# Border entries spread two to a turn, and a batch's table columns read ahead of the wait for its sums

## Chip, cores and metric

The kernel runs on one core of a Trainium2 chip. The metric is the device time in microseconds (us) of one launch; lower is better. PE, DVE (VectorE), ACT (ScalarE), POOL (GpSimd) and SP (SyncE) are the engines' names in the profile.

## What is computed

Three message passing layers over a graph of N = 12,500 nodes and E = 400,000 edges, which are sorted by `dst`. In layers 0 and 1 each edge gets its own small matrix from an edge network, the features of its `dst` node are multiplied by it, and the message is averaged into its `src` node. Cut to what matters:

```python
w = relu(edge_attr @ w1 + b1) @ w2 + b2              # per edge
msg = concat([einsum('ei,eij->ej', x[dst], wa), einsum('ei,eij,ec->ejc', x[dst], wb, sh1)])
out = segment_sum(msg, src) / max(count, 1)          # layer 0; layer 1 is alike
```

Layer 2 gathers by `src`, multiplies by a relation's matrix and sums into `dst`. The change touches layers 0 and 1 alone.

## The kernel before

**Order of work.** Edges are taken in groups of GE = 640 (5 tiles of 128), U = 5 groups a turn, 125 turns. The edges lie by `dst`, but the sum goes to `src`, so `conv_pass` (layers 0 and 1) works in two parts that overlap. The first part makes the messages and POOL scatters each message row to its place in a table in HBM (`sorted0`, `sorted1`) that is ordered by chunk (CHUNKS = 5 chunks of CT = 25 turns) and, within a chunk, by `src` bucket (HALF = 49 buckets). The second part reads groups of 640 rows of that table back, makes a 0/1 matrix on DVE and ACT (`which`), multiplies on PE (one-hot times rows), and adds the result on DVE to one column of a table of sums in SBUF (`sums`).

**Entries.** A group of 640 table rows mostly lies in one bucket, so each group has one main entry; where a bucket begins inside a group, a border entry reads that group again for the new bucket. A chunk has CG = 125 main entries and FIX = 50 places for border entries (49 used): 175 entries, V = 7 for each of its 25 turns, and 875 in all for a layer. Three small tables in SBUF, `entry_row`, `entry_col` and `entry_code`, say for each entry which table row it starts at, which bucket column of `sums` it goes to, and which code it matches. Before the change they list a chunk's 125 main entries first and its border entries after them. The tables are filled on DVE ahead of layer 0, in a chain in which each instruction waits for the one before (lines 565 to 593).

**Batches.** The seven entries of a turn are taken in five batches, `TAKEN = ((0, 1), (2,), (3, 4), (5,), (6,))`: two batches are pairs and three are singles. SP's `load_sorted` (L1154 on) reads each entry's row from `entry_row` into a register (`value_load`, L1163) and issues the load of 640 rows (L1164). ACT's `relative` (L1366) and DVE's `find_which` (L1490) make the 0/1 matrix; PE's `sum_into` (L1290) multiplies and raises `block_sums`. DVE's `add_from` (L1499 on) waits for `block_sums`, reads the column number from `entry_col` (L1503), waits for the addition before (`entries_added`), adds (L1506), and after the batch waits for its own last addition and raises `block_added` (L1509), which frees PE's bank.

**Stages.** The reading back lags by OFFSET = CT + 3 = 28 turns, because a chunk must be complete in HBM. So each of the two layers has 28 turns with the first part alone, 97 turns with both (here called **the stage with both parts**; DVE's order by turn is in the `pipelined` call under `if layer == 0` or `else`), then the three turns of reading back that lag behind (**the drain**, three turns with no messages), and, when every scatter has landed, BESIDE = 100 to 124, 25 turns of reading back alone (**the tail**: `sum_late`, `add_late`; DVE alternates `find_which` of batch u with `add_late` of batch u - 2). In the drain of layer 0 all batches share one bank of PSUM, in that of layer 1 two banks, and in the tail five. `pipelined` (L82 on) writes a hardware loop for the turns that are alike, whose branch is L111, and single turns at both ends. `need` (L78) is a wait; waits and register steps run on an engine's sequencer, which hands the work to the engine proper and goes on.

Of the kernel before, what the change touches and what calls it, by code (L numbers as in the profile page):

```python
# [23 lines left out]
ALU = mybir.AluOpType  # L24
# [3 lines left out]
P = 128  # L28
N = 12500
E = 400000  # L30
NT = E // P
G = 5
U = 5
GE = G * P
NG = NT // G
# [18 lines left out]
HALF = BLK // 2  # L54
# [9 lines left out]
V = 7  # L64
# [51 lines left out]
def build(nc, x, eaT, he, ev, indices, dst_cols, dst_first, meta, w1, b1, w2, bn0, bn1, ws, wa, basis, comp, out):  # L116
    ctx = ExitStack()
    with ctx:
        def sb(name, shape, dt=FP32, on=ctx):
            return on.enter_context(nc.sbuf_tensor(name, shape, dt))  # L120
# [299 lines left out]
        with ExitStack() as st:  # L420
# [19 lines left out]
            fix = sb("fix", [P, 6, CHUNKS * HALF], on=st)  # L440
# [59 lines left out]
            def _(dve):  # L500
# [64 lines left out]
                first_edge, group, over, spill, low, high = (fix[:, k, :] for k in range(6))  # L565
# [10 lines left out]
                chain(nc.vector.tensor_scalar(by_chunk(high), bucket_of, float(SPAN), None, ALU.mult))  # L576
                chain(nc.vector.tensor_tensor(high, high, low, ALU.add))
                of_code, of_row, of_col = (a[:].rearrange("p (c i) -> p c i", c=CHUNKS) for a in (entry_code, entry_row, entry_col))
                caught = slice(CG, CG + HALF)
                chain(nc.vector.memset(of_code[:, :, CG:], -8.0 * SPAN * HALF))  # L580
                chain(nc.vector.memset(of_row[:, :, CG:], 0))
                chain(nc.vector.memset(of_col[:, :, CG:], 0))
                chain(nc.vector.tensor_scalar(of_code[:, :, caught], by_chunk(high), -1.0, None, ALU.mult))
                chain(nc.vector.tensor_scalar(of_row[:, :, caught], by_chunk(group), float(NG - 1), float(GE), ALU.min, ALU.mult))
                chain(nc.vector.tensor_copy(of_col[:, :, caught], bucket_of))
                by_group = lambda a: a[:].rearrange("p (c i) -> p c i", c=CHUNKS)
                chain(nc.vector.tensor_copy(of_row[:, :, 0:CG], by_group(edges_i)))
# [4 lines left out]
                chain(nc.vector.tensor_scalar(of_code[:, :, 0:CG], by_group(main), -float(SPAN), None, ALU.mult))  # L592
                chain(nc.vector.tensor_copy(of_col[:, :, 0:CG], by_group(main)))
# [470 lines left out]
        def conv_pass(layer, semaphores, bucket_sems, sums):  # L1064
# [23 lines left out]
            with ExitStack() as st:  # L1088
# [32 lines left out]
                def _(sp):  # L1121
# [32 lines left out]
                    def load_sorted(turn, u, late=False):  # L1154
# [7 lines left out]
                        for v in TAKEN[u]:  # L1162
                            row = sp.value_load(entry_row[0:1, bass.ds(turn * V + v, 1)], min_val=0, max_val=E - GE)  # L1163
# [228 lines left out]
                def _(dve):  # L1392
# [106 lines left out]
                    def add_from(bank, turn, u):  # L1499
                        need(dve, block_sums, turn * U + u + 1)  # L1500
                        for v in TAKEN[u]:
# [302 lines left out]
```

## Time and profile before

| | |
|---|---|
| runs | 13218.56, 13218.81, 13222.14 us; median 13218.81 us |
| the profiled execution's own time | 13219.7 us |
| its span, first to last instruction | 13217.9 us |
| granted TensorE clock, mean | 0.874 |
| busy: PE, DVE, ACT, POOL | 72%, 82%, 54%, 68% of the span |
| layer 0: both parts; drain; tail | about 1250 to 4460; 4470 to 4520; 4520 to 4800 us |
| layer 1: both parts; drain; tail | about 5790 to 8850; 8850 to 8881; 8881 to 9155 us |
| layer 2 | from about 9200 us to the end |

How to read it: the durations below are of the profiled execution, and are compared with its own 13219.7 us. A timeline row gives the start of a run of equal instructions, how long it lasted, the engine and line, and in brackets the idle time of the engine ahead of it with what ended that; an instruction can start a little before the one ahead of it ends. DVEq and SPq are the sequencers of DVE and SP.

### The profile page before, as it was taken

What the parts mean: (1) busy time and instruction counts of PE and PEld (TensorE: products, weight loads), DVE (VectorE), ACT (ScalarE), POOL (GpSimd) and SP (SyncE); (2) the same over time, 40 slices, a digit from 0 to 9 for tenths busy, and PEclk for the clock granted to TensorE, in tenths of its full rate; (3) what the DMA queues carried; (4) which work ended last, traced back from release to release, by engine and by line L of the source; (5) the groups of instructions that cost most, each with busy time, mean ns of one, the idle gap of its engine ahead of it and who ended that gap; (6) DMA issues with size and microseconds to landing.
All of it is one profiled execution on the core that took longest, in us unless ns stands there. A gap on an engine that the chain in (4) does not pass through costs nothing. (4 is left out here: it accounts for less than half of the span.)

```text
span 13217.9 us, 330447 instructions
## 1 busy us (share of the span) xinstructions
PE 9562.3 (72%) x70993; PEld 5676.1 (43%) x70994; DVE 10773.4 (82%) x24073; ACT 7124.7 (54%) x19631; POOL 9016.9 (68%) x9389
## 2 busy tenths in 40 slices
PE   2888888888888646666677677753777777777776
PEld 2545555555555434444444444442333333333332
DVE  7788999999999876678888888886777777777776
ACT  0556777777777644456666666665333333333332
POOL 0677777777777417777777777760777777777775
PEclk8999999999999758888888888875888888888887
DMA  1333444444444323333344344331222222222221
GB/s 73 90 88 95 109 109 108 109 108 108 109 108 108 85 71 61 61 70 75 75 75 76 75 76 75 75 64 42 40 40 40 40 40 40 40 40 40 40 40 30
DMA packets 1487786, 942.32 MB, mean 71 GB/s; under 512 B 780995, under 2 KB 1395115, under 8 KB 1486267
## 3 DMA queue, kind: packets, MB, share of 16 engines
q1 hardware_dynamic: 1187672, 796.44, 26.8%
q0 software_dynamic: 300000, 144.60, 6.1%
q8 instruction: 43, 0.70, 0.0%
q14 instruction: 71, 0.58, 0.0%
HBM read 729.67 MB, written 210.18 MB: 71 GB/s over the span
## 5 line engine op out<-in xcount | busy, mean ns | idle before, releaser
L763 POOL DMA_INDIRECT rows_2w<-x_tab,idx_2w x3125 | 2956.4, 946 | 1302.3 <-issue 952.1
L1192 POOL DMA_INDIRECT sorted<-payload_0w,dest_0w x3125 | 3018.9, 966 | 1138.0 <-issue 1002.6
L1192 POOL DMA_INDIRECT sorted<-payload_1w,dest_1w x3125 | 3018.4, 966 | 987.2 <-issue 887.7
L812 PE MATMUL ps_w_2w<-rel_parts,onehot_2w 128*128 128x272 bf16 x9375 | 1932.0, 324 | 982.8 <-DVE prod_2w L1007 914.7
L1237 PE MATMUL ps_w_1w<-w_sb,hid_1w 128*128 128x320 f32 x6250 | 2332.5, 531 | 25.9 <-DVE prod_1w L1429 25.5
L1237 PE MATMUL ps_w_0w<-w_sb,hid_0w 128*128 128x320 f32 x6250 | 2011.9, 453 | 324.3 <-DVE prod_0w L1429 258.9
L873 ACT ACTIVATE in_window_2w<-distance_2w,ones 128x640 f32<-128x640 f32 x625 | 517.3, 828 | 2324.5 <-PE ps_sum_2w L828 2324.3
L1237 PEld LDWEIGHTS ps_w_1w<-w_sb,hid_1w 128*128 128x128 f32 x6250 | 1392.9, 233 | 634.9 <-issue 318.9
L812 PEld LDWEIGHTS ps_w_2w<-rel_parts,onehot_2w 128*128 128x128 bf16 x9375 | 726.6, 105 | 1887.5 <-DVE prod_2w L1007 1056.1
L1007 DVE TENSOR_TENSOR prod_2w<-ps_w_2w,rows_2w 128x544 f32<-128x544 f32 x1250 | 1032.3, 862 | 592.5 <-DMA rows_2w<-x_tab,idx_2w 578.9
L1429 DVE TENSOR_TENSOR prod_1w<-ps_w_1w,rows_1w 128x640 f32<-128x640 f32 x1250 | 1230.9, 985 | 265.4 <-PE ps_w_1w L1237 259.7
L828 PE MATMUL ps_sum_2w<-in_window_2w,msg_2w 128*32 128x128 f32 x6250 | 1441.8, 318 | 4.8 <-DVE msg_2w L1043 4.8
L1237 PEld LDWEIGHTS ps_w_0w<-w_sb,hid_0w 128*128 128x128 f32 x6250 | 1090.9, 190 | 737.9 <-DVE prod_0w L1429 417.2
L1429 DVE TENSOR_TENSOR prod_0w<-ps_w_0w,rows_0w 128x640 f32<-128x640 f32 x1250 | 1235.2, 988 | 19.2 <-PE ps_w_0w L1237 19.0
L1446 DVE TENSOR_REDUCE msg_1w<-prod_1w 128x80 f32<-128x1600 f32 x625 | 1137.1, 1819 | 0.0
L1446 DVE TENSOR_REDUCE msg_0w<-prod_0w 128x100 f32<-128x1600 f32 x625 | 1133.6, 1814 | 0.1
L1322 ACT ACTIVATE hid_0w<-ps_in_0w,b_sb 96x320 f32<-96x320 f32 x1250 | 650.4, 520 | 865.2 <-PE ps_in_0w L1224 506.4
L1224 PE MATMUL ps_in_1w<-window_1w,reads_1w 128*128 128x32 bf16 x9375 | 341.1, 179 | 969.7 <-ACT reads_1w L1312 953.3
L868 ACT ACTIVATE distance_2w<-places,from_first_2w 128x128 f32<-128x128 f32 x3125 | 981.1, 389 | 110.7 <-DVEq L926 29.7
L1024 DVE TENSOR_REDUCE msg_2w<-prod_2w 128x85 f32<-128x1360 f32 x625 | 974.7, 1560 | 0.0
L1208 PE MATMUL ps_in_0w<-feat_0w,w_sb 128*96 128x320 f32 x2500 | 888.6, 437 | 107.2 <-ACT rows_0w L1335 89.6
L828 PEld LDWEIGHTS ps_sum_2w<-in_window_2w,msg_2w 128*32 128x32 f32 x6250 | 466.6, 116 | 889.3 <-issue 883.7
(309 smaller groups left out, 14896.5 us busy)
## 6 DMA issues: line engine op xcount, KB each, us to landing
got_0w<-sorted SPq DMA_DIRECT2D x875, 120.0 KB
targets_0w<-short SPq DMA_DIRECT2D x625, 160.0 KB
targets_1w<-short SPq DMA_DIRECT2D x625, 160.0 KB
types_2w<-short SPq DMA_DIRECT2D x625, 160.0 KB
feat_0w<-eaT SPq DMA_DIRECT2D x625, 120.0 KB
hidden<-hid_0w SPq DMA_DIRECT2D x625, 120.0 KB
hid_1w<-hidden SPq DMA_DIRECT2D x625, 120.0 KB
got_1w<-sorted SPq DMA_DIRECT2D x875, 65.0 KB
```

Source lines behind the costliest of these rows:

```text
L763: nc.gpsimd.indirect_dma_start(out=rows[:, u, g, :], out_offset=None, in_=table, in_offset=bass.IndirectOffsetOnAxis(ap=idx[:, u, frm, g:g ...
L812: mm = nc.tensor.matmul(ps_w[:, g, 0:wcols], onehot[:, u, g * P:(g + 1) * P], rel_parts[:, k, :], start=k == 0, stop=k == 2)
L828: mm = nc.tensor.matmul(ps_sum[0:fw, u % 3, 0:P], msg[:, u, g, start:start + fw], in_window[:, u, g, :], start=g == 0, stop=g == G - 1)
L868: ins = nc.scalar.activation(distance[:, g * P:(g + 1) * P], places[:], ACT.Abs, bias=from_first[:, bass.ds(n * G + g, 1)], scale=-1.0)
L1007: nc.vector.tensor_tensor(prod[:, RING[u], g0:g1, :].rearrange("p g (j i) -> p g j i", i=ni), ps_w[:, g0:g1, 0:wcols].rearrange("p g (j i) ...
L1024: nc.vector.reduce_sum(msg[:, u, :, 0:nj], prod[:, RING[u]].rearrange("p g (j i) -> p g j i", i=ni), AX.X).then_inc(msg_ready if layer == ...
L1192: nc.gpsimd.indirect_dma_start(out=table, out_offset=bass.IndirectOffsetOnAxis(ap=dest[:, u, g:g + 1], axis=0), in_=payload[:, u, g, :], i ...
L1208: nc.tensor.matmul(ps_in[0:DH, 0:GE // 2], w1_sb[:], feat[:, u, c * (GE // 2):(c + 1) * (GE // 2)], start=True, stop=True).then_inc(hid_mm, 1)
L1237: mm = nc.tensor.matmul(ps_w[:, g, 0:W], hid[:, u, g * P:(g + 1) * P], w2_sb[:, layer, :], start=True, stop=True)
L1322: nc.scalar.activation(hid[0:DH, u, c * (GE // 2):(c + 1) * (GE // 2)], ps_in[0:DH, 0:GE // 2], ACT.Relu, bias=b1_sb[:]).then_inc(hid_read ...
L1429: nc.vector.tensor_tensor(prod[:, RING[u], g0:g1, :].rearrange("p g (j i) -> p g j i", i=ni), ps_w[:, g0:g1, 0:W].rearrange("p g (j i) -> ...
L1446: nc.vector.reduce_sum(msg[:, u, :, 0:nj], prod[:, RING[u]].rearrange("p g (j i) -> p g j i", i=ni), AX.X).then_inc(msg_ready if layer == ...
```

## The change

It does three things. The lists are laid out by turn: places 0 to 4 of a turn's seven hold its own five main entries, places 5 and 6 two border entries of the chunk, the 49th standing in the last turn. SP no longer reads the row of a main entry from the table, because it follows from the turn; it still reads those of places 5 and 6. And DVE's `add_from` reads the columns of all entries of its batch ahead of its wait for `block_sums`.

```diff
@@ -437,7 +437,7 @@
             edges_i = sb("edges_i", [P, NG], I32, on=st)
             reached = sb("reached", [P, NG], on=st)
             main = sb("main", [P, NG], on=st)
-            fix = sb("fix", [P, 6, CHUNKS * HALF], on=st)
+            fix = sb("fix", [P, 7, CHUNKS * HALF], on=st)
             fix_i = sb("fix_i", [P, CHUNKS * HALF], I32, on=st)
             ps_cols = ps("ps_cols", [P, 2, BANK], on=st)
             ps_count = ps("ps_count", [P, 2, BANK], on=st)
@@ -562,7 +562,7 @@
                                                   begin[0:HALF, c:c + 1], None, ALU.is_ge))
                 nc.vector.drain().then_inc(reached_ready, 1)
 
-                first_edge, group, over, spill, low, high = (fix[:, k, :] for k in range(6))
+                first_edge, group, over, spill, low, high, bucket_no = (fix[:, k, :] for k in range(7))
                 by_chunk = lambda a: a.rearrange("p (c b) -> p c b", c=CHUNKS)
                 bucket_of = half[:, :].unsqueeze(1).broadcast_to([P, CHUNKS, HALF])
                 chain(nc.vector.tensor_copy(by_chunk(first_edge), starts[:, :, :, 0]))
@@ -573,24 +573,31 @@
                 chain(nc.vector.tensor_tensor(group, group, spill, ALU.add))
                 chain(nc.vector.scalar_tensor_tensor(out=over, in0=spill, scalar=-float(GE), in1=over, op0=ALU.mult, op1=ALU.add))
                 chain(nc.vector.tensor_scalar(low, over, 0.0, 4.0 * SPAN * HALF, ALU.is_le, ALU.mult))
-                chain(nc.vector.tensor_scalar(by_chunk(high), bucket_of, float(SPAN), None, ALU.mult))
+                chain(nc.vector.tensor_copy(by_chunk(bucket_no), bucket_of))
+                chain(nc.vector.tensor_scalar(high, bucket_no, float(SPAN), None, ALU.mult))
                 chain(nc.vector.tensor_tensor(high, high, low, ALU.add))
-                of_code, of_row, of_col = (a[:].rearrange("p (c i) -> p c i", c=CHUNKS) for a in (entry_code, entry_row, entry_col))
-                caught = slice(CG, CG + HALF)
-                chain(nc.vector.memset(of_code[:, :, CG:], -8.0 * SPAN * HALF))
-                chain(nc.vector.memset(of_row[:, :, CG:], 0))
-                chain(nc.vector.memset(of_col[:, :, CG:], 0))
-                chain(nc.vector.tensor_scalar(of_code[:, :, caught], by_chunk(high), -1.0, None, ALU.mult))
-                chain(nc.vector.tensor_scalar(of_row[:, :, caught], by_chunk(group), float(NG - 1), float(GE), ALU.min, ALU.mult))
-                chain(nc.vector.tensor_copy(of_col[:, :, caught], bucket_of))
-                by_group = lambda a: a[:].rearrange("p (c i) -> p c i", c=CHUNKS)
-                chain(nc.vector.tensor_copy(of_row[:, :, 0:CG], by_group(edges_i)))
+                by_turn = lambda a: a[:].rearrange("p (t v) -> p t v", v=V)
+                pairs = HALF // 2
+                fixes = lambda a: a[:].rearrange("p (c t v) -> p c t v", c=CHUNKS, v=V)[:, :, 0:pairs, U:V]
+                last_fix = lambda a: a[:].rearrange("p (c i) -> p c i", c=CHUNKS)[:, :, PER - 2]
+                in_pairs = lambda a: by_chunk(a)[:, :, 0:2 * pairs].rearrange("p c (t k) -> p c t k", k=2)
+                last_of = lambda a: by_chunk(a)[:, :, HALF - 1]
+                chain(nc.vector.memset(by_turn(entry_code)[:, :, U:V], -8.0 * SPAN * HALF))
+                chain(nc.vector.memset(by_turn(entry_row)[:, :, U:V], 0))
+                chain(nc.vector.memset(by_turn(entry_col)[:, :, U:V], 0))
+                for c in range(CHUNKS):
+                    chain(nc.vector.tensor_scalar(by_chunk(group)[:, c], by_chunk(group)[:, c], float((c + 1) * CG - 1), None, ALU.min))
+                for dst, src in ((fixes, in_pairs), (last_fix, last_of)):
+                    chain(nc.vector.tensor_scalar(dst(entry_code), src(high), -1.0, None, ALU.mult))
+                    chain(nc.vector.tensor_scalar(dst(entry_row), src(group), float(GE), None, ALU.mult))
+                    chain(nc.vector.tensor_scalar(dst(entry_col), src(bucket_no), 0.0, None, ALU.add))
                 dve.wait_ge(main_out, 1)
                 for c in range(2):
                     n0, n1 = c * (NG // 2), (NG // 2, NG)[c]
                     chain(nc.vector.tensor_scalar(main[:, n0:n1], ps_main[:, c, 0:n1 - n0], -1.0, None, ALU.add))
-                chain(nc.vector.tensor_scalar(of_code[:, :, 0:CG], by_group(main), -float(SPAN), None, ALU.mult))
-                chain(nc.vector.tensor_copy(of_col[:, :, 0:CG], by_group(main)))
+                by_slot = main[:].rearrange("p (t u) -> p t u", u=U)
+                chain(nc.vector.tensor_scalar(by_turn(entry_code)[:, :, 0:U], by_slot, -float(SPAN), None, ALU.mult))
+                chain(nc.vector.tensor_copy(by_turn(entry_col)[:, :, 0:U], by_slot))
 
         passed = sem("passed")
 
@@ -1160,7 +1167,8 @@
                         need(sp, block_sums, batch - U + 1)
                         sp.sem_inc(passed)
                         for v in TAKEN[u]:
-                            row = sp.value_load(entry_row[0:1, bass.ds(turn * V + v, 1)], min_val=0, max_val=E - GE)
+                            row = ((turn * U + v) * GE if v < U else
+                                   sp.value_load(entry_row[0:1, bass.ds(turn * V + v, 1)], min_val=0, max_val=E - GE))
                             sp.dma_start(got[:, v].rearrange("p g f -> p (g f)"),
                                          table[bass.ds(row, GE), :].rearrange("(p g) f -> p (g f)", p=P)).then_inc(sorted_in[v], 16)
 
@@ -1497,10 +1505,10 @@
                         add_from(ps_w[:, u], turn, u)
 
                     def add_from(bank, turn, u):
+                        cols = [dve.value_load(entry_col[0:1, bass.ds(turn * V + v, 1)], min_val=0, max_val=HALF - 1) for v in TAKEN[u]]
                         need(dve, block_sums, turn * U + u + 1)
-                        for v in TAKEN[u]:
+                        for v, col in zip(TAKEN[u], cols):
                             at = (v - TAKEN[u][0]) * 2 * ncols
-                            col = dve.value_load(entry_col[0:1, bass.ds(turn * V + v, 1)], min_val=0, max_val=HALF - 1)
                             part = sums[:, :, bass.ds(col, 1), :].rearrange("p h b f -> p h (b f)")
                             need(dve, entries_added, turn * V + v)
                             ins = nc.vector.tensor_tensor(part, bank[:, at:at + 2 * ncols].rearrange("p (h f) -> p h f", h=2),
```

## Rows read from the trace of the kernel before

**Rows 1.** The page: busy time of each engine, and DVE's busy tenths in 40 slices
```profile
PE 9562.3 (72%) x70993; PEld 5676.1 (43%) x70994; DVE 10773.4 (82%) x24073; ACT 7124.7 (54%) x19631; POOL 9016.9 (68%) x9389
...
DVE  7788999999999876678888888886777777777776
```

**Rows 2.** Windows: stretch, length, then PE, PEld, DVE, ACT, POOL busy, clock, DMA
```profile
1600.00:4300.00 2700.00, 2279.49 (x18817) 1536.15 (x18815) 2574.58 (x6062) 2016.03 (x5736) 1952.34 (x2023) 1.00 0.42 109
4470.00:4520.00 50.00, 19.19 (x230) 16.33 (x230) 27.19 (x114) 27.72 (x74) 11.58 (x12) 0.50 0.25 67
4540.00:4780.00 240.00, 126.54 (x1491) 105.51 (x1492) 172.99 (x748) 169.57 (x451) 0.00 (x0) 0.50 0.28 76
5700.00:8500.00 2800.00, 1963.24 (x17004) 1354.31 (x17004) 2468.62 (x6082) 1705.26 (x4888) 2128.82 (x2202) 0.86 0.40 75
...
8930.00:9130.00 200.00, 70.96 (x1272) 57.78 (x1273) 138.15 (x640) 145.12 (x385) 0.00 (x0) 0.50 0.18 43
```

**Rows 3.** Groups of instructions, POOL, layer 1 with both parts (5700 to 8500)
```profile
L1192 POOL DMA_INDIRECT sorted<-payload_1w,dest_1w x2202 | 2130.0, 967 | 671.5 <-issue 616.9 <-DVE payload_1w L1467 36.0 <-ACT payload_1w L1359 12.2
```

**Rows 4.** Timeline of DVE in the tail of layer 0, parts of one turn
```profile
4566.88 1.66 DVE L1490 TENSOR_SCALAR which_0w<-span,code_0w 128x256 bf16<-128x256 bf16 x8 [0.31 <-DVE sums_0w L1506]
...
4568.45 0.33 DVE L1506 TENSOR_TENSOR sums_0w<-ps_w_0w,sums_0w 128x170 f32 x1
...
4568.99 0.34 DVE L1506 TENSOR_TENSOR sums_0w<-ps_w_0w,sums_0w 128x170 f32 x1 [0.20 <-DVE sums_0w L1506]
...
4571.25 0.88 DVE L1490 TENSOR_SCALAR which_0w<-span,code_0w 128x256 bf16<-128x256 bf16 x4 [0.24 <-DVE sums_0w L1506]
...
4572.29 0.34 DVE L1506 TENSOR_TENSOR sums_0w<-ps_w_0w,sums_0w 128x170 f32 x1 [0.17 <-issue]
...
4573.15 0.33 DVE L1506 TENSOR_TENSOR sums_0w<-ps_w_0w,sums_0w 128x170 f32 x1 [0.52 <-DVE sums_0w L1506]
...
4574.22 1.66 DVE L1490 TENSOR_SCALAR which_0w<-span,code_0w 128x256 bf16<-128x256 bf16 x8 [0.74 <-ACT code_0w L1366]
```

**Rows 5.** Line 1503 on DVE's sequencer: first 4567.2 to 4569, then 4571.4 to 4573.1
```profile
L1503 DVEq TENSOR_LOAD <-entry_col x2: 300/305/310, 4567.4 to 4568.3; - x2
...
L1503 DVEq FUSED_REGOPS  x4: 53/122/190, 4571.5 to 4572.7; - x4
L1503 DVEq TENSOR_LOAD <-entry_col x2: 304/308/311, 4571.5 to 4572.4; - x2
L1503 DVEq SEQ_ASSERT  x2: 23/23/23, 4572.1 to 4573.0; - x2
```

**Rows 6.** The loop's branch (L111) on DVE's sequencer, tail of layer 0
```profile
L111 DVEq COMPARE_BRANCH  x21: 56/56/56, 4551.2 to 4776.2; - x21
```

**Rows 7.** Timeline of DVE, layer 0 with both parts: a pair's two additions
```profile
3006.10 0.81 DVE L1506 TENSOR_TENSOR sums_0w<-ps_block_0w,sums_0w 128x170 f32 x2
```

**Rows 8.** Line 1503 on DVE's sequencer, 3001 to 3003.5: duration in ns, starts
```profile
L1503 DVEq TENSOR_LOAD <-entry_col x2: 307/312/316, 3001.9 to 3002.8; - x2
```

**Rows 9.** Line 78 on DVE's sequencer in the drain of layer 0: waits by themselves
```profile
L78 DVEq EVENT_SEMAPHORE  x13: 21/21/21, 4479.8 to 4515.7; - x13
```

**Rows 10.** Timeline of DVE in the tail of layer 1: a pair
```profile
8998.45 0.26 DVE L1506 TENSOR_TENSOR sums_1w<-ps_w_1w,sums_1w 128x96 f32 x1 [0.16 <-issue]
8999.30 0.26 DVE L1506 TENSOR_TENSOR sums_1w<-ps_w_1w,sums_1w 128x96 f32 x1 [0.59 <-DVE sums_1w L1506]
```

**Rows 11.** Timeline of PE and DVE in the drain of layer 0: one pair
```profile
4491.08 1.59 PE L1290 MATMUL ps_block_0w<-got_0w,which_0w 128*128 128x85 bf16 x20 [1.51 <-DVEq L1509]
...
4493.45 0.34 DVE L1506 TENSOR_TENSOR sums_0w<-ps_block_0w,sums_0w 128x170 f32 x1 [1.67 <-PE ps_block_0w L1290]
...
4494.21 0.34 DVE L1506 TENSOR_TENSOR sums_0w<-ps_block_0w,sums_0w 128x170 f32 x1 [0.42 <-DVE sums_0w L1506]
```

**Rows 12.** Waits of SP's queue in the tail of layer 0: total, times, longest (us)
```profile
SPq L1161 <- PE ps_w_0w L1290: 44.2, 22, 2.0
```

**Rows 13.** Line 569, DVE, ahead of layer 0: one small step of the chain, ns
```profile
L569 DVE TENSOR_SCALAR fix_i<-fix x1: 291/291/291, 313.9 to 313.9; 128x245 int32<-128x245 f32 x1
```

## The prediction

> **What bounds the kernel now.** I read the page first: DVE is the busiest engine at 82% of the span, but its busy share changes by stage [rows 1], so the average says little, and I took windows by stage next [rows 2]. In layer 0 with both parts (1600 to 4300) DVE is busy 2574.6 of 2700 us, 95%: it sets the pace. In layer 1 with both parts (5700 to 8500) it is POOL: its 2202 scatters take 967 ns each with 0.30 us ahead of each, (2130.0 + 671.5) / 2202 = 1.27 us, no other wait among them, and that fills the 2800 us [rows 3]. So in this stage a small loss or gain on DVE, SP or PE is not seen. In the tails POOL has nothing to do, and DVE is busy only 173.0 of 240 us and 138.2 of 200 us [rows 2]. The rest of the tail had to be found on DVE's timeline.
>
> **Who sets the pace of the tail.** There the idle pieces around the additions are short, equal and repeat each turn: 0.17 us "issue" ahead of an addition, 0.52 us between the two additions of a pair [rows 4]. They fall where DVE's sequencer reads a column (L1503): the first read of this pair starts at 4571.5 and the second at 4572.4, and the addition between them starts at 4572.29 [rows 4, 5]. The branch of the loop comes every (4776.2 - 4551.2) / 20 = 11.25 us [rows 6]. I read this as a turn set by DVE and its own sequencer, with no other engine late.
>
> **What a read costs.** From a TENSOR_LOAD's start to its assertion's are 0.6 us (4571.5 to 4572.1, 4572.4 to 4573.0); with the address step of 53 ns and a gap of some 40 ns before, and the assertion's 23 ns, a read takes the sequencer 0.72 us [rows 5]. Where the sequencer is ahead of the engine this is free: in layer 0 with both parts the reads start at 3001.9 and 3002.8, and the pair they serve starts at 3006.10, its additions 0.81 - 0.33 = 0.48 us apart [rows 7, 8]. That 0.48 us is what a second addition needs behind the first: the addition, the wait for it, an address step. In the tail the same distance is 4573.15 - 4572.29 = 0.86 us, because the second read, issued when the first addition has started, is longer than the addition [rows 4].
>
> **Part 1, the reads moved ahead of the wait, in the tails.** Before, the second read of a pair ran beside the first addition. After, both stand ahead of it, one behind the other, and the first addition starts one read later.
> - A pair behind four `which` instructions: the first addition 0.72 us later, the second 0.48 behind it instead of 0.86: 0.72 + 0.48 - 0.86 = +0.34 us.
> - A pair behind eight: the first read's load starts at 4567.4, so its address step at 4567.3; two reads end at 4568.75, address step and dispatch (0.10) give 4568.85 where it was 4568.45, and the second addition comes at 4569.33 where it was 4568.99: +0.34 us [rows 4, 5].
> - The wait for `block_sums` rode on a read's address step. Now it stands beside the wait for `entries_added` ahead of one instruction. Where two waits meet in the unrolled turns, one gets an instruction by itself, 21 ns long [rows 9]. The tail shows none, so I bound it from 0 to 0.10 us (a whole address step) and take 0.07, since 21 ns and a gap are nearest. It is on the path of four batches a turn (both pairs, the two singles behind four `which`): +0.28 us. The third single stands behind eight and is covered.
>
> A turn of layer 0's tail: 0.34 + 0.34 + 0.28 = +0.96 us, by 25 turns +24.0 us. In layer 1 an addition takes 0.26 us instead of 0.34, so the covered distance is 0.40 us, and the bare one 8999.30 - 8998.45 = 0.85 [rows 10]: 0.72 + 0.40 - 0.85 = +0.27 a pair, a turn +0.82, by 25 turns +20.5 us. Behind the later addition wait DVE's next `which` and so everything in the turn; PE and SP are early and do not get it back.
>
> **Part 1 in the drains.** In layer 0's drain one bank makes PE and DVE wait for each other. PE's pair starts at 4491.08 and lasts 1.59 us; the first addition starts at 4493.45, 0.78 us after PE's end, and the second 0.76 us later [rows 11]. Here the wait is the late one and the reads fit in front of it: 0.17 us are left of the 0.78, and 0.48 of the 0.76: -0.9 us a pair, and some -0.55 us for the one single behind four `which` (the others are covered by eight). A turn: -2.3 us; three turns: -7 us. In layer 1's drain two banks leave DVE the pace, as in the tail: 3 x 0.8 = +2.4 us.
>
> **Part 1 in the stages with both parts.** Layer 0: nothing, since the sequencer is 3 us ahead and needs 0.8 of it [rows 7, 8]. If that cover were gone it would cost as in the tail. Bounds, should a step land on the path or leave it: +0.07 x 5 x 97 = +34 us, and -0.10 x 2 x 97 = -19 us, if the second address is made ahead of its wait. I take 0. Layer 1: POOL covers it [rows 3].
>
> **Part 2, SP's five reads fewer a turn, and the order.** SP waits for PE in the tail, 44.2 us in 22 waits, 2.0 us a turn, so it has time to spare [rows 12]. An entry that SP issues sooner still waits for its buffer, which `block_sums` frees. Loads, bytes, matmuls and additions stay as many. I cost it at 0; its cover is that wait. The fill of the tables has 16 steps of the chain where it had 8: a copy of 625 columns goes, five that come have 49 columns. Between 0 and 8 x 0.33 (a step of 291 ns and its gap) = 2.6 us [rows 13]; I take +1.
>
> **Sum.** 24.0 + 20.5 - 7 + 2.4 + 1 = +41 us on the profiled execution's 13219.7 us. That one stands 0.9 us above the median of the runs, so 13218.8 + 41 = 13260 us.
>
> On the reads: DVE's row says 304 ns for the load and 0.72 us for the whole read [rows 5]. The Trainium skill (DMA: Bandwidth & Descriptors, "Latency and other measured facts") puts a floor of about 600 ns under a `tensor_load` and says that the compiler unrolls it fourfold to amortize it. By that page's 600 ns, with no other step, a pair would change by +0.22 us (an estimate) and not by +0.34; and reads that amortize each other speak for the second rival.
>
> **Rivals.**
> 1. *No instruction more for the wait.* It may ride on the addition's address step; the tail's rows show no wait by itself. Then 50 x 0.28 = 14 us and the drain's 1 go: 13245 us, on the very edge of a change that can be told.
> 2. *Two reads in a row overlap.* Against it: each read's load is followed by steps that use its value before the next begins. For it: no row shows two reads without an addition between. If the second adds only its load's 0.30 us, a pair changes by 0.30 + 0.48 - 0.86 = -0.08 us, in layer 1 by -0.15; with the wait's 0.28 a turn changes by about +0.1, and all by -2 us: 13217 us. If the second cost nothing, near 13195 us.
> 3. *SP sets the pace of the tail* (faster). For it: once a turn DVE is idle for 0.74 us, put down to ACT's `code` [rows 4], which waits for SP's loads. Then SP's saved reads remove it, DVE's own additional steps are hidden, and 50 x 0.74 = 37 us go, with the drain's 7: 13176 us. It decides only if SP's spare time in a turn is near 0; it is 2.0 us [rows 12], and that idle piece is as long in every turn and sits at the loop's branch [rows 4, 6].
> 4. *Layer 1's stage gets slower.* If later additions hold PE's banks until POOL runs dry, up to 97 x 0.96 = +93 us: 13350 us. POOL never waited there [rows 3].
>
> **Chances.** About 0.2% (26 us) is what a measurement of this kernel can tell from no change. Forecast 0.48; rival 1 0.18, half of it on each side of that bound; rival 2 0.15; rival 3 0.07; rival 4 0.06; a second addition that starts sooner everywhere (+12 us) 0.04; other gains 0.02. Faster 0.07 + 0.02 = 0.09; same 0.09 + 0.15 + 0.04 = 0.28; slower 0.48 + 0.09 + 0.06 = 0.63. The range takes in the forecast, rivals 1 and 2 with their bounds, and most of the +34 us of layer 0's stage: 13198 to 13288 us.
>
> **What would show it.** Right: in the tails the branch comes every 12.2 us (layer 0, from 11.25), the first addition of a pair starts some 0.7 us later behind its `which`, and the second follows in 0.48; the drain of layer 0 is some 7 us shorter; the stages keep their lengths. Wrong: two loads of L1503 closer than 0.7 us; a branch still every 11.25 us or less; the layer 0 stage changed by more than 5 us; or a POOL wait over 0.3 us in layer 1.

## The result and the profile after

The changed kernel takes 13254.4 us (median of 10 runs, 13251.3 to 13257.0), the kernel before 13219.6 us beside it (median of 10): a ratio of 1.0026 [1.0017, 1.0034], so slower, by some 35 us. The profiled executions stand the same way: spans of 13251.4 and 13217.9 us.

The windows by stage, in the order PE, PEld, DVE, ACT, POOL busy, clock, DMA [rows 2]. The last window is a later one than before's:
```profile
1600.00:4300.00 2700.00, 2279.25 (x18821) 1535.74 (x18819) 2574.21 (x6061) 2017.14 (x5737) 1952.52 (x2024) 1.00 0.42 109
4470.00:4520.00 50.00, 25.18 (x314) 21.58 (x315) 35.58 (x154) 34.01 (x91) 10.69 (x11) 0.53 0.31 85
4540.00:4780.00 240.00, 116.00 (x1367) 96.63 (x1368) 159.62 (x683) 160.83 (x411) 0.00 (x0) 0.50 0.26 69
5700.00:8500.00 2800.00, 1996.87 (x16988) 1350.52 (x16986) 2473.68 (x6072) 1699.45 (x4879) 2128.54 (x2203) 0.85 0.39 75
8950.00:9150.00 200.00, 66.43 (x1190) 54.02 (x1190) 129.92 (x596) 139.21 (x358) 0.00 (x0) 0.50 0.17 40
```
The two stages with both parts do the same work in the same time: in layer 0 DVE's busy time is 0.4 us off (2574.2 for 2574.6), and in layer 1 POOL gets through one scatter more. In layer 1 DVE is busy 5 us longer and PE 34 us, PE with 16 matmuls fewer on record and at a mean granted clock of 0.85 for 0.86; the stage is no longer for it. In the drain of layer 0 (second line) more gets done in 50 us, 314 matmuls for 230 and 154 instructions on DVE for 114. In the tail of layer 0 (third line) less: 683 instructions on DVE in 240 us for 748.

The branch of DVE's loop gives the length of a turn. Tail of layer 0, then tail of layer 1:
```profile
L111 DVEq COMPARE_BRANCH  x20: 56/56/56, 4542.3 to 4775.8; - x20
...
L111 DVEq COMPARE_BRANCH  x17: 56/56/56, 8938.5 to 9126.9; - x17
```
Layer 0: (4775.8 - 4542.3) / 19 = 12.29 us, from 11.25 [rows 6]. Layer 1: (9126.9 - 8938.5) / 16 = 11.78 us; before, 18 branches from 8934.0 to 9120.3 give 10.96.

DVE's timeline in the tail of layer 0, one turn: start, duration, group, and in brackets the idle time ahead of it
```profile
4594.24 0.87 DVE L1498 TENSOR_SCALAR which_0w<-span,code_0w 128x256 bf16<-128x256 bf16 x4 [0.32 <-DVE sums_0w L1514]
4595.34 0.33 DVE L1514 TENSOR_TENSOR sums_0w<-ps_w_0w,sums_0w 128x170 f32 x1 [0.23 <-issue]
4595.99 1.66 DVE L1498 TENSOR_SCALAR which_0w<-span,code_0w 128x256 bf16<-128x256 bf16 x8 [0.32 <-DVE sums_0w L1514]
4598.01 0.34 DVE L1514 TENSOR_TENSOR sums_0w<-ps_w_0w,sums_0w 128x170 f32 x1 [0.36 <-issue]
4598.50 0.34 DVE L1514 TENSOR_TENSOR sums_0w<-ps_w_0w,sums_0w 128x170 f32 x1
...
4600.83 0.87 DVE L1498 TENSOR_SCALAR which_0w<-span,code_0w 128x256 bf16<-128x256 bf16 x4 [0.25 <-DVE sums_0w L1514]
4602.76 0.82 DVE L1514 TENSOR_TENSOR sums_0w<-ps_w_0w,sums_0w 128x170 f32 x2 [1.05 <-PE ps_w_0w L1298]
4604.31 1.66 DVE L1498 TENSOR_SCALAR which_0w<-span,code_0w 128x256 bf16<-128x256 bf16 x8 [0.73 <-DVE sums_0w L1514]
```
Read it against [rows 4]. The pair behind eight comparisons starts 4598.01 - 4595.99 = 2.02 us after them, where it was 1.57, and its second addition follows in 0.49 and not 0.54: +0.40 us. The pair behind four starts 1.93 us after them, where it was 1.04, and the second addition follows in 0.82 - 0.34 = 0.48 and not 0.86: +0.51 us. The idle 1.05 us ahead of it are put down to PE, whose matmuls for that pair were over at 4598.7; it was DVE's own sequencer that filled them, as its lines for that stretch (4600.9 to 4602.6) show:
```profile
L1508 DVEq TENSOR_LOAD <-entry_col x2: 303/309/315, 4601.0 to 4601.8; - x2
L1508 DVEq SEQ_ASSERT  x2: 23/23/23, 4601.6 to 4602.3; - x2
...
L78 DVEq ALU_OP  x1: 40/40/40, 4602.4 to 4602.4; - x1
L78 DVEq EVENT_SEMAPHORE  x1: 21/21/21, 4602.5 to 4602.5; - x1
```
Two reads, one behind the other, the second's load some 0.7 us behind the first's; then a register step of `need` (line 78), and its wait, which stands by itself. In the whole tail these lone waits of line 78 are 95 in 19 turns, five a turn, one for each batch; before there was none:
```profile
L78 DVEq EVENT_SEMAPHORE  x95: 21/21/21, 4544.0 to 4774.5; - x95
```
The drain of layer 0 on DVE and PE, where the reads now lie in front of a wait that is late anyway [rows 11], down to its last addition:
```profile
4490.70 1.59 PE L1298 MATMUL ps_block_0w<-got_0w,which_0w 128*128 128x85 bf16 x20 [1.24 <-DVEq L1517]
4492.44 0.82 DVE L1514 TENSOR_TENSOR sums_0w<-ps_block_0w,sums_0w 128x170 f32 x2 [0.94 <-PE ps_block_0w L1298]
...
4508.18 0.34 DVE L1514 TENSOR_TENSOR sums_0w<-ps_block_0w,sums_0w 128x170 f32 x1 [1.32 <-PE ps_block_0w L1298]
```
PE ends at 4492.29 and the first addition starts 0.15 us later (0.78 before), the second 0.48 us behind it (0.76 before). The last addition of the drain starts at 4508.18, in the kernel before at 4519.76.

The time adds up from those places. Up to the end of layer 0's drain it is -11.6 us, of which 1.0 was won ahead of the drain and 10.6 in it; layer 0's tail, from the last addition of the drain to the tail's own last (4800.8, now 4814.9), +25.7; what lies between the layers +1.6; the stage of layer 1 -1.8; drain and tail of layer 1 (321.3 us, now 340.0) +18.7, of it the drain -0.9; layer 2 and the rest +0.9. The sum is +33.5, as the spans differ. Of these terms only layer 0's drain and the two tails are clear of what such a stretch differs by from kernel to kernel: over the twelve kernels of this text the piece between the layers lasts 90.2 to 92.2 us, the stage of layer 1 3940.7 to 3946.9, and layer 2 and the rest 4058.2 to 4067.5.

POOL in layer 1 with both parts, and SP's waits in the tail of layer 0, against [rows 3, 12]:
```profile
L1200 POOL DMA_INDIRECT sorted<-payload_1w,dest_1w x2203 | 2128.6, 966 | 671.8 <-issue 632.1 <-DVE payload_1w L1475 33.2 <-ACT payload_1w L1367 3.7
```
```profile
SPq L1168 <- PE ps_w_0w L1298: 118.1, 78, 2.6
```
POOL is as it was. SP waits more, 118 us in place of 44: it had time to spare and now has more.

### The profile page after: what moved, and what is told of

The parts are those of the page before. It is cut to its first block and busy times, and to the rows that moved or that the text cites. A ratio compares the mean times of both kernels' runs of the same rounds, so it can differ in the third digit from the quotient of the medians.

```text
span 13251.4 us, 326668 instructions
## 1 busy us (share of the span) xinstructions
PE 9561.0 (72%) x70993; PEld 5665.5 (43%) x70994; DVE 10775.2 (81%) x24081; ACT 7135.4 (54%) x19631; POOL 9014.2 (68%) x9389
## 5 line engine op out<-in xcount | busy, mean ns | idle before, releaser
L1245 PE MATMUL ps_w_1w<-w_sb,hid_1w 128*128 128x320 f32 x6250 | 2366.2, 534 | 80.6 <-DVE prod_1w L1437 78.1
```

What stands on the lines that cost most here:

```text
L1245: mm = nc.tensor.matmul(ps_w[:, g, 0:W], hid[:, u, g * P:(g + 1) * P], w2_sb[:, layer, :], start=True, stop=True)
```

## The experiments

Ten kernels ran. The diffs are cut to the lines that matter, and other lines between them are left out. The theory was that of the prediction: a read costs DVE's sequencer 0.72 us; moved in front of the wait it is lost where the sequencer sets the pace (tails) and free where PE does (the drain of layer 0). The rivals were that order and SP carry part of the effect, that the lone waits and not the reads do, and that reads in a row overlap.

**The reads put back behind the wait, the new order kept.**
```diff
-                        cols = [dve.value_load(entry_col[0:1, bass.ds(turn * V + v, 1)], min_val=0, max_val=HALF - 1) for v in TAKEN[u]]
                         need(dve, block_sums, turn * U + u + 1)
-                        for v, col in zip(TAKEN[u], cols):
+                        for v in TAKEN[u]:
+                            col = dve.value_load(entry_col[0:1, bass.ds(turn * V + v, 1)], min_val=0, max_val=HALF - 1)
```


> The changed kernel with its new order of the entries, and with the column reads of VectorE back behind the wait, as before. Theory A (the reads placed ahead of the wait lengthen the tails, the order and SyncE's saved reads cost and give nothing): 13219 to 13222 us, a turn of the tails back at 11.25 and 10.96 us, the drain of layer 0 back at its old length. Theory B (the new order, or what SyncE does, made it slower): about 13250 us, with tail turns that stay near 12.3 and 11.8 us. Theory C (SyncE's saved reads help and are hidden behind the reads' loss): under 13205 us, tail turns shorter than 11.2 us.

Measured: 13218.4 us (11 runs), ratio 1.0 [0.9991, 1.0009]; turns of 11.22 and 10.85 us in the tails, 33.41 in layer 0's stage. The new order, SP's five reads fewer and the longer fill change nothing that can be told from these runs, whose interval reaches some 12 us to either side.

**The reads moved alone, in the old order.**
```diff
+                        cols = [dve.value_load(entry_col[0:1, bass.ds(turn * V + v, 1)], min_val=0, max_val=HALF - 1) for v in TAKEN[u]]
                         need(dve, block_sums, turn * U + u + 1)
-                        for v in TAKEN[u]:
+                        for v, col in zip(TAKEN[u], cols):
-                            col = dve.value_load(entry_col[0:1, bass.ds(turn * V + v, 1)], min_val=0, max_val=HALF - 1)
```


> The kernel before, with its old order of the entries, and only VectorE's reads of a batch's columns moved ahead of the wait. Theory A: the whole effect, 13252 to 13256 us, tail turns of 12.3 and 11.8 us. Theory B: 13219 to 13222 us. If the order mattered to the reads (SyncE late without its saved reads), tail turns would differ from the changed kernel's by more than 0.1 us.

Measured: 13257.6 us (7 runs), ratio 1.0030 [1.0019, 1.0041]: all of the change's effect. But it is not made in the same places. A turn of layer 0's tail takes 12.05 us, 0.24 less than in the changed kernel, and a turn of layer 0's stage 33.52, 0.10 more, which over 97 turns is some 10 us. That the total fits as well as it does is in part luck: against the changed kernel it has some 10 us more in the stage and 5 us less in the tail. A difference of over 0.1 us in a turn of the tail was to speak for the order as its cause; the last two runs take that up.

**Reads ahead in the drains and stages only, the tails as before.**
```diff
                     def add_block(turn, u):
-                        add_from(ps_block[:, banks[u]], turn, u)
+                        add_from(ps_block[:, banks[u]], turn, u, True)
                     def add_late(turn, u):
-                        add_from(ps_w[:, u], turn, u)
+                        add_from(ps_w[:, u], turn, u, False)
```
(with False, each column is read behind the wait, ahead of its addition.)


> The changed kernel, with the reads ahead of the wait in add_block (stages with both parts and drains) and behind it, as before, in add_late (the tails). Theory A: tail turns back at 11.25 and 10.96 us, the drain of layer 0 still some 11 us shorter than before: 13207 to 13211 us. Rival (the drain's gain came from SyncE's saved reads and the order): the same time here, but then the drain is short in e1_reads_back as well. Rival (the drain's gain is given back when the tail starts): 13218 to 13222 us.

Measured: 13209.0 us (11 runs), ratio 0.9994 [0.9985, 1.0003]; turns of 11.08 and 10.95 in the tails. The drain keeps its gain (its last addition at 4506.0) and the tails' loss is gone: 45 us between this kernel and the changed one, the size of the two tails (25.7 + 19.6). The gain alone is below what can be told. Layer 0's turn of 11.08 is 0.17 under the 11.25 of the kernel before, though its tail reads in the same way; that too comes back below.

**The next batch's column read right behind this batch's last addition (tails).** The idea turned round: a read in front of a wait that is late is free, so put it in front of the wait for the addition, while the next comparisons run.
```diff
                     def add_late(turn, u):
+                        first_col = already.pop() if already else read(turn, TAKEN[u][0])
                         need(dve, block_sums, turn * U + u + 1)
                         for v in TAKEN[u]:
+                            add_entry(ps_w[:, u], turn, u, v, first_col if v == TAKEN[u][0] else read(turn, v))
+                        if u != (U - 1 - 2) % U and not last:
+                            already.append(read(turn + (u + 1) // U, TAKEN[(u + 1) % U][0]))
                         need(dve, entries_added, turn * V + TAKEN[u][-1] + 1)
```


> Reads ahead in add_block; in the tails the first column of the next batch is read right behind this batch's last addition, while VectorE's sequencer waits for that addition anyway, and a pair's second column beside the pair's first addition. If VectorE's own sequencer sets the pace of the tail (theory A), a turn becomes 10.1 us in layer 0 (1.2 us less than 11.25: 0.25 or 0.17 for each single behind four which instructions, and 0.55 and 0.06 for the pairs, the remainder in steps) and about 9.6 us in layer 1, in all 13145 to 13165 us. If SyncE, ScalarE or TensorE stand close behind (rival), a turn stays over 10.9 us with waits of VectorE for PE sums or for code: 13195 us or more.

Measured: 13183.9 us (8 runs), ratio 0.9974 [0.9963, 0.9984], faster than both kernels; turns of 10.74 and 10.59, where 10.1 and 9.6 were expected. The direction was right, the size was missed: the time lies 19 us above the upper end of what was expected, and the gain against the kernel before is 34 us instead of 53 to 73. The timeline of its tail shows where:
```profile
4599.63 0.80 DVE L1519 TENSOR_TENSOR sums_0w<-ps_w_0w,sums_0w 128x170 f32 x2
4601.12 0.88 DVE L1498 TENSOR_SCALAR which_0w<-span,code_0w 128x256 bf16<-128x256 bf16 x4 [0.69 <-PE ps_w_0w L1298]
```
The comparisons behind this pair wait 0.69 us, where a pair without a read behind it is followed after 0.3. The read takes 0.72 us, the addition that it runs beside 0.33, and the difference, 0.39 us, is new idle time (0.46 in layer 1, whose additions take 0.26). Behind the single that follows eight comparisons it is 0.17 us more (0.49 for 0.32), and behind one of the other singles 0.06. Together that is most of the 0.64 us by which the turn is longer than expected.

**The same, with that read in front of the pair's second addition.** Against the kernel just above.
```diff
                         for v in TAKEN[u]:
                             col = first_col if v == TAKEN[u][0] else read(turn, v)
+                            if v != TAKEN[u][0] and goes_on:
+                                read_next()
                             add_entry(ps_w[:, u], turn, u, v, col)
```


> As the run before it, with the next batch's first column read in the tails, but where a batch is a pair this read stands in front of the pair's second addition (behind the read of the pair's second column) and not behind it. Theory (in the run before, a turn kept 10.74 us in layer 0 and 10.59 in layer 1 because behind a pair's last addition the next read of 0.72 us outlasts the wait for that addition by some 0.35 us): moved up, the read delays the second addition by at most as much as it saves behind it, and where PE or the addition holds, it is free. At the best 0.35 us a turn in layer 0 and 0.45 in layer 1 come off for each of the two pairs with a single behind it: turns of about 10.4 and 10.1, 13164 us. Rival A (the read is on the path wherever it stands, since the pair's first addition of 0.34 us covers no second read): turns of 10.7 and 10.6, 13184 us. Rival B (two reads beside one addition delay the second addition by 0.72 us and only 0.35 come back): turns of 11.4 and 11.3, some 13220 us.

Measured: 13171.3 us (5 runs, 13169.2 to 13173.0), ratio 0.9961 [0.9948, 0.9975], the fastest here; turns of 10.49 and 10.35. The branch in layer 0's tail, and DVE's timeline:
```profile
L111 DVEq COMPARE_BRANCH  x22: 50/56/56, 4550.0 to 4770.3; - x22
...
4597.91 0.33 DVE L1519 TENSOR_TENSOR sums_0w<-ps_w_0w,sums_0w 128x170 f32 x1
4598.50 0.34 DVE L1519 TENSOR_TENSOR sums_0w<-ps_w_0w,sums_0w 128x170 f32 x1 [0.26 <-DVE sums_0w L1519]
4599.16 0.87 DVE L1498 TENSOR_SCALAR which_0w<-span,code_0w 128x256 bf16<-128x256 bf16 x4 [0.32 <-PE ps_w_0w L1298]
```
The 0.69 us are 0.32 now, and the second addition comes 0.59 behind the first instead of 0.47: 0.37 won, 0.12 given back, -0.25 us a turn. The theory named the place and the way, and put the saving too high (0.35 to 0.45), because it took the delay of the second addition as nothing. Only one pair a turn has such a read behind it; the expectation speaks of two, but its turns count one.

**Only the pairs ahead in the tails, only the singles ahead.** One run each, against the kernel whose tails read as before (13209 us; 11.08 and 10.95).
```diff
-                        add_from(ps_w[:, u], turn, u)
+                        add_from(ps_w[:, u], turn, u, len(TAKEN[u]) == 2)
```


> The changed kernel, in whose tails only the pairs' columns are read ahead of the wait for PE's sums; the singles read behind it as before the change. The drains stay as changed. Measured against the kernel with the change in the drains alone, whose turns are 11.08 us in layer 0's tail and 10.95 in layer 1's. Theory (a pair pays 0.34 us in layer 0 and 0.27 in layer 1 for its second read in front of the first addition, and 0.07 for the wait that stands alone): turns of 11.08 + 2 x 0.41 = 11.90 and 10.95 + 2 x 0.34 = 11.63, so about 13209 + 38 = 13247 us. Rival (the loss lies in the extra waits of all batches alike, 4 a turn, and not in the pairs' second reads): half of the whole, turns of 11.7 and 11.4, 13232 us.

> The counterpart: in the tails only the singles' columns are read ahead of the wait for PE's sums. Theory (a single has one read on either side of the wait, and pays only the lone wait, 0.07 us behind four comparisons and nothing behind eight): turns of 11.08 + 0.14 = 11.22 us in layer 0's tail and 10.95 + 0.14 = 11.09 in layer 1's, about 13209 + 7 = 13216 us. Rival (the loss lies in all batches alike): turns of 11.7 and 11.4, 13232 us. A second rival, that a single gains because its read now runs in front of a wait for PE that is late: turns below 11.0, under 13209 us.

Measured, pairs: 13250.1 us, turns of 12.15 (11.90 expected) and 11.61 (11.63). Singles (`== 1` in place of `== 2`): 13221.0 us, turns of 11.46 (11.22) and 11.10 (11.09). So the pairs carry most of the loss and the rival of equal shares falls; in layer 1 both sizes came out. In layer 0 each turn is some 0.25 us too long, and in both kernels alike. Behind the pair that ends a turn, the comparisons of the next turn come late, first in the kernel compared with, then with the singles ahead, then with the pairs:
```profile
4604.31 1.66 DVE L1498 TENSOR_SCALAR which_0w<-span,code_0w 128x256 bf16<-128x256 bf16 x8 [0.59 <-DVE sums_0w L1516]
```
```profile
4609.86 1.27 DVE L1498 TENSOR_SCALAR which_0w<-span,code_0w 128x256 bf16<-128x256 bf16 x6 [0.83 <-DVE sums_0w L1516]
```
```profile
4604.49 1.66 DVE L1498 TENSOR_SCALAR which_0w<-span,code_0w 128x256 bf16<-128x256 bf16 x8 [0.83 <-DVE sums_0w L1516]
```
0.83 - 0.59 = 0.24 us at the loop's branch, about half of it ahead of the branch and half behind, and nothing there that either edit touches. In the kernel before the same piece is 0.74 [rows 4], in the changed kernel 0.73.

**One read more for each batch of the tails.** The first column a second time, ahead of the wait; the value is not used.
```diff
-                        cols = [dve.value_load(entry_col[0:1, bass.ds(turn * V + v, 1)], min_val=0, max_val=HALF - 1) for v in TAKEN[u]]
+                        cols = {v: read(v) for v in TAKEN[u]}
+                        if more:
+                            read(TAKEN[u][0])
```


> The changed kernel with one read more in each batch of the tails, its first column a second time, ahead of the wait; the value is not used. Nothing is left out. Theory (reads in a row do not overlap, each takes DVE's sequencer 0.72 us, and in the tails all of it is on the path): 4 batches a turn pay 0.72 us and the single behind eight comparisons, which has some slack, 0.3 to 0.7: turns of 12.29 + 3.4 = 15.7 us in layer 0 and 11.77 + 3.4 = 15.2 in layer 1, about 13254 + 50 x 3.4 = 13424 us. Rival A (a further read overlaps the one before it and adds its load's 0.30 us alone): 5 x 0.30 = 1.5 us a turn, 13329 us. Rival B (the reads are hidden and the loss is that of the waits): under 13265 us.

Measured: 13404.6 us (one run), +150 on the changed kernel and 19 us under the 13424 of the theory; turns of 15.27 and 14.64 us, +2.98 and +2.87, where +3.4 was expected.
```profile
L111 DVEq COMPARE_BRANCH  x16: 56/56/56, 4550.8 to 4779.8; - x16
...
L1508 DVEq TENSOR_LOAD <-entry_col x3: 299/301/302, 4602.6 to 4603.9; - x3
L1508 DVEq SEQ_ASSERT  x3: 23/23/23, 4603.2 to 4604.5; - x3
```
```profile
4602.17 1.66 DVE L1498 TENSOR_SCALAR which_0w<-span,code_0w 128x256 bf16<-128x256 bf16 x8 [0.32 <-DVE sums_0w L1518]
4604.81 0.34 DVE L1518 TENSOR_TENSOR sums_0w<-ps_w_0w,sums_0w 128x170 f32 x1 [0.98 <-issue]
```
The first fence is the loop's branch and then the reads' line on the sequencer (2 us of the tail), the second DVE's timeline there. Three loads in 1.3 us, each with an assertion of its own 0.6 us behind it: none overlaps. The further read adds 0.62 us and not 0.72, as the same column needs no new address step: the sequencer shows two of them for these three reads. The four batches on the path start 0.53 to 0.74 us later than in the changed kernel, 2.53 together, and the single behind eight comparisons 0.42, in all 2.95 of the 2.98. The rivals (1.5 us a turn; nothing) fall. The Trainium skill (DMA: Bandwidth & Descriptors, "Latency and other measured facts") puts a floor of about 600 ns under a `tensor_load`, unrolled fourfold to amortize it; the trace agrees with the floor (0.62 us from one read to the next), and of an amortizing three reads in a row show nothing.

**Three and eight idle instructions ahead of the loops.** They stand in the reads-alone kernel, in the old order, run once, and change nothing in its loops.
```diff
                     after = OFFSET * U
+                    for _ in range(3 if layer == 0 else 0):
+                        nc.vector.drain()
```


> The kernel with the reads alone moved (old order), and three VectorE drain instructions once, ahead of layer 0's loops; they cost under 1 us themselves and move the code behind them. In the kernel with the reads alone a turn of layer 0's stage lasts 33.52 us instead of 33.42, and the 0.10 us stand in one place of the turn: between the address step of one second addition and that addition. Theory (this pause, like the 0.10 to 0.14 us by which the branch of the tail's loop differs among kernels with the same instructions, belongs to where the code happens to lie): in at least one of the two shifted kernels the pause stands elsewhere in the turn, a stage turn without it on the path is 33.42 us and the kernel some 10 us faster (13247 instead of 13257), and the distance from the tail's branch to the next step is not 0.17 us. Rival (the pause belongs to the moved reads with the old order): 33.52 us and the same place in both, 13258 us.

> As the run before it, with eight drain instructions instead of three. Theory (the pause belongs to where the code lies): the pause of 0.10 us stands at another place of the turn than in the run before, so that the two kernels' stage turns, tail turns or branch distances differ by about 0.1 us although their loops hold the same instructions. Rival (it belongs to the moved reads): both alike, 33.52 us a stage turn and 0.17 us from the tail's branch to the next step, 13258 us.

Measured: 13253.2 us with three and 13253.2 with eight (one run each; 13247 was expected). In both a turn of layer 0's stage is 33.41 us again (33.52 without them) and a turn of its tail 12.29 (12.05 without). The pair of additions in the stage, without the shift and then with three instructions:
```profile
3030.28 0.32 DVE L1506 TENSOR_TENSOR sums_0w<-ps_block_0w,sums_0w 128x170 f32 x1
3030.84 0.34 DVE L1506 TENSOR_TENSOR sums_0w<-ps_block_0w,sums_0w 128x170 f32 x1 [0.24 <-DVE sums_0w L1506]
```
```profile
3025.30 0.80 DVE L1506 TENSOR_TENSOR sums_0w<-ps_block_0w,sums_0w 128x170 f32 x2
```
0.56 us from one addition to the next there, 0.80 - 0.33 = 0.47 here, by nothing but three instructions that run once. The same shift took away a gain of 0.24 us a turn in the tail. So the reads-alone kernel's odd turns belong neither to the moved reads nor to the order of the entries, as both are the same here. That they belong to where the code lies is the reading that fits; the idle instructions also delay the loops a little, and no run tells the two apart. Nor was the kernel without them run again beside these two; but in its own batch of runs it held its time in all seven, and the other kernels of that batch had stage turns of 33.39 to 33.42. Without the odd turns it is the changed kernel to 1.2 us. The two shifted kernels differ in one place of layer 0's tail: the pair behind four comparisons starts 1.81 us after them with three instructions and 1.92 with eight, and ahead of the loop's branch the first is 0.11 us the longer, so that their turns are equal.

## Why the prediction was right, and where its terms were off

The forecast was 13260 us, slower; measured were 13254.4. By its own steps:
- **Who sets the pace of the tail.** DVE's sequencer: shown by the read added to each batch (+2.98 us a turn in layer 0) and by the kernel that takes reads off its path (10.49 us a turn, from 11.25).
- **Tail of layer 0**, +24.0 us forecast, +25.7 measured. The pair behind eight comparisons came as forecast (+0.40 for 0.34 + 0.07), the singles behind four nearly (1.10 us from comparisons to addition, 1.05 before: +0.05 for 0.07). The pair behind four was mis-sized, +0.51 for 0.41. The 0.10 us are a pause ahead of its first addition; with three idle instructions it stood ahead of the branch, with eight here again. So it moves with instructions outside the loop, and it was in no term of the sum.
- **Tail of layer 1**, +20.5 forecast, +19.6 measured, by two terms that were off in opposite ways, so that their sum fits by luck: the pair behind eight gave +0.20 us and the one behind four +0.46, for 0.34 each. The first is small because the kernel before had a pause of its own there: its second addition came 0.66 us behind the first, and with the reads put back 0.54. The second:
```profile
8994.54 0.88 DVE L1498 TENSOR_SCALAR which_1w<-span,code_1w 128x256 bf16<-128x256 bf16 x4 [0.24 <-PE ps_w_1w L1298]
8996.49 0.66 DVE L1514 TENSOR_TENSOR sums_1w<-ps_w_1w,sums_1w 128x96 f32 x2 [1.07 <-PE ps_w_1w L1298]
```
It starts 1.95 us after its comparisons (1.04 before), and its additions are 0.40 apart (0.85 before) [rows 10]. Here too some 0.11 us are such a pause: with the singles alone ahead, where this pair reads behind the wait, it starts 1.15 us after its comparisons and not 1.04.
- **The lone wait**, taken as 0.07 us, is there in every batch and costs 0.05 to 0.06 where it is on the path. Rival 1 is out.
- **Reads in a row** do not overlap. Rival 2 is out.
- **Drain of layer 0**, -7 us forecast, -10.6 measured: the term most off. The pair gave the 0.9 us forecast (0.63 ahead of its first addition, 0.28 ahead of the second). But two batches that I had down as covered won some 0.16 us each, a turn shrank by 3.0 us (14.8 to 11.8) and not by 2.3, and the drain begins before the stage's last message is reduced, so that three and a half turns shrink and not three.
- **Drain of layer 1**, +2.4 us forecast, -0.9 measured: the wrong sign. The size is loose, but the sign is borne out: from the stage's last reduction to the drain's last addition it is 46.8 and 47.1 us in the two kernels that read behind the wait there, and 43.8 to 46.7 in the ten that read ahead of it. I had taken DVE for the pace there, as in the tail. DVE's timeline for the pair behind eight comparisons, before and then after:
```profile
8852.07 1.66 DVE L1490 TENSOR_SCALAR which_1w<-span,code_1w 128x256 bf16<-128x256 bf16 x8 [0.22 <-DVE sums_1w L1506]
8854.01 0.26 DVE L1506 TENSOR_TENSOR sums_1w<-ps_block_1w,sums_1w 128x96 f32 x1 [0.28 <-issue]
8854.77 0.26 DVE L1506 TENSOR_TENSOR sums_1w<-ps_block_1w,sums_1w 128x96 f32 x1 [0.51 <-DVE sums_1w L1506]
```
```profile
8865.59 1.66 DVE L1498 TENSOR_SCALAR which_1w<-span,code_1w 128x256 bf16<-128x256 bf16 x8 [0.23 <-DVE sums_1w L1514]
8867.29 0.66 DVE L1514 TENSOR_TENSOR sums_1w<-ps_block_1w,sums_1w 128x96 f32 x2
```
Its first addition came 1.94 us after the comparisons, and not 1.57 as in the tail: a wait was late there. Now it comes after 1.70, and the second 0.40 behind it instead of 0.76: -0.60 us, where +0.34 was forecast. The pair behind four pays (0.89 and 1.55 us to the first addition, +0.66, less 0.36 behind it: +0.30). The trace of the kernel before shows which wait was the late one, in the read's line on the sequencer and in PE's timeline:
```profile
L1503 DVEq TENSOR_LOAD <-entry_col x1: 300/300/300, 8853.3 to 8853.3; - x1
...
8852.27 1.36 PE L1290 MATMUL ps_block_1w<-got_1w,which_1w 128*128 128x48 bf16 x30 [3.14 <-DVEq L1509]
```
The pair's first read starts 1.2 us after the comparisons (0.5 in layer 0's tail [rows 4, 5]), and PE's matmuls, which had waited for a bank, start at 8852.27: the first 20 of the 30 are the pair's and end just ahead of the read. So PE's sums were late, as in the drain of layer 0, and the read behind them was on the path. No run of its own tests it.
- **Stages, order, SP, fill**: 0, 0, 0 and +1 us forecast; the kernel with the reads put back has a ratio of 1.0. Rival 3 (SP sets the pace) is out with it, rival 4 by POOL's unchanged row. That POOL never waited in that stage is more than its row says: 48 of its 671.5 us of idle time are put down to DVE and ACT [rows 3], 37 of 671.8 in the changed kernel. But none of these pieces is longer than the 0.3 us that stand ahead of every scatter, so the reading holds.

The sum was +41 us, the spans differ by 33.5. The two drains make up 6.9 us of the 7.5; the others, up to 2 us each, nearly cancel.

## What to carry to other kernels

Reading a table value ahead of a wait pays only where that wait is the late one. Where the engine's own sequencer sets the pace, the read is moved from beside an addition to the front of it, and costs what it used to hide. So look in each stage for what ends last, and put the read beside the longest instruction or the latest wait that stands ahead of it: here the wait for the batch's own last addition, which turned +35 us into -50 (some 11 of the 50 are the gain of layer 0's drain, which the changed kernel has too).

## What the runs showed of the hardware that was not expected

- A value read takes DVE's sequencer 0.72 us with its address step and 0.62 us without, and reads in a row add up in full.
- A wait for PE's sums that no longer has a read behind it stands as an instruction of its own, 21 ns long; where a single's addition is on the path, that was worth 0.05 to 0.06 us.
- Loops of the same instructions differ by 0.10 to 0.24 us a turn from kernel to kernel, in one or two fixed places of the turn (ahead of an addition; ahead of the loop's branch; behind it). Three idle instructions that run once, ahead of the loop, changed it: 33.52 to 33.41 us, 12.05 to 12.29. Over some hundred turns that is 10 us, as much as a real effect of this size. The Trainium skill (Runtime: NRT & Kernel Launch, "Instruction fetch mechanics") tells of instructions fetched in blocks ahead of their use, and of a stall where a taken branch leaves what is at hand; it may be that, but no run here shows the fetching, and the cause stays open.
